# The last token tile of a product-key expert layer with its matrices stationary and its 80 tokens moving

## The diff under test

The last tile's products are turned round. For each half of the 256 output columns, 128 columns of `downT` or `ue` are the stationary operand and the 80 tokens of `actT` or `sil` move; all are plain fp32, without splits. The result has the output columns on the partitions, so each half is copied out of PSUM (the first by ScalarE, the second by VectorE), transposed back by TensorE against the identity, scaled and added to the residual on VectorE, and stored by itself. The first half's transpose stands in the middle of the second half's products. The splitting work for the last tile on ScalarE and VectorE is left out.

```diff
--- before.py
+++ after.py
...
-        w_end = nc.alloc_sbuf_tensor_at("w_end", [128, EX - SPLIT_E, Q * valid(TILES - 1)], F32R, offset=dense_base + 4 * 2 * SPLIT_E * D)
-        ue_end = nc.alloc_sbuf_tensor_at("ue_end", [128, EX, D], F32R, offset=ue_base)
...
+        turned = sb("turned", [128, DC, Q * valid(TILES - 1)])
...
@@ SyncE: the stores @@
+            r = Q * valid(TILES - 1)
+            for k in range(DC):
+                sp.wait_ge(fin_ready, TILES + k)
+                sp.dma_start(out[T - r:T, k * 128:(k + 1) * 128],
+                             fin[0:r, (TILES - 1) % 2, k * 128:(k + 1) * 128]).then_inc(st_out[(TILES - 1) % 2], 16)
...
@@ ScalarE @@
-            for i in range(SPLIT_FROM * FIRST, len(rounds)):
+            for i in range(SPLIT_FROM * FIRST, (TILES - 1) * FIRST):
                 j = rounds[i][0]
                 act.wait_ge(pe_out, j - 1)
                 act.wait_ge(g_ready, i + 1)
                 nc.scalar.copy(of_round(w_hi(j), i), weighted(sil, i)).then_inc(w_top, 1)
-                if j == TILES - 1:
-                    nc.scalar.copy(of_round(w_end, i), weighted_end(sil, i)).then_inc(w_end_top, 1)
-                if j == TILES - 2:
-                    for c in range(2 * (i - n_end + FIRST), 2 * (i - n_end + FIRST) + 2):
-                        nc.scalar.copy(up_part(ue_hi_end, c), up_part(ue[:, SPLIT_E:EX, :], c)).then_inc(end_top, 1)
+
+            act.wait_ge(pe_half, 1)
+            nc.scalar.copy(turned[:, 0, :], ps[:, 4, 0:Q * valid(TILES - 1)]).then_inc(half_out, 1)
@@ VectorE, in the loop over rounds @@
-                if j >= SPLIT_FROM and last:
+                if SPLIT_FROM <= j < TILES - 1 and last:
                     weighted_rest(i)
-                if j == TILES - 1:
-                    dve.wait_ge(w_end_top, i - n_end + 1)
-                    chain(nc.vector.tensor_tensor(weighted_end(sil_r, i), weighted_end(sil, i),
-                                                  of_round(w_end.bitcast(F32), i), ALU.subtract), w_end_rest)
...
-                if i == len(rounds) - 1:
-                    for c in range((EX - SPLIT_E) // 2):
...
-                        chain(nc.vector.tensor_tensor(up_part(ue_end[:, SPLIT_E:EX, :], c), up_part(ue[:, SPLIT_E:EX, :], c),
-                                                      up_part(ue_hi_end.bitcast(F32), c), ALU.subtract), end_rest)
...
-            finish(TILES - 1)
+
+            v = valid(TILES - 1)
+            dve.wait_ge(st_out[(TILES - 1) % 2], 16 * ((TILES - 1) // 2))
+            for k in range(DC):
+                if k == 1:
+                    dve.wait_ge(pe_half, 2)
+                    chain(nc.vector.tensor_copy(turned[:, 1, :], ps[:, 5, 0:Q * v]), half_out)
+                dve.wait_ge(pe_turned, k + 1)
+                own_d = slice(k * 128, (k + 1) * 128)
+                chain(nc.vector.scalar_tensor_tensor(fin[0:Q * v, (TILES - 1) % 2, own_d], ps[0:Q * v, 2 * k, 0:128],
+                                                     1.0 / WSCALE, resid[0:Q * v, TILES - 1, own_d], ALU.mult, ALU.add),
+                      fin_ready)
@@ TensorE @@
...
-                        mm(acc, top_w, top_u, start=False, stop=False)
-                        mm(acc, top_w, ue_end[:, e, :], start=False, stop=False)
-                        last = mm(acc, sil_r[:, e, own], top_u, start=False, stop=(e == EX - 1))
-                        continue
...
-            opened(TILES - 1)
-            experts(TILES - 1, 0, SPLIT_E, n_p)
-            experts(TILES - 1, SPLIT_E, EX, n_p)
+
+            rest = slice((TILES - 1) * 128, T)
+            width = Q * valid(TILES - 1)
+
+            def turned_half(k, lo, hi):
+
+                acc = ps[:, 4 + k, 0:width]
+                for e in range(lo, hi):
+                    last = mm(acc, ue[:, e, k * 128:(k + 1) * 128], sil[:, e, rest], start=False, stop=(e == EX - 1))
+                if hi == EX:
+                    last.then_inc(pe_half, 1)
+
+            def turned_back(k):
+
+                pe.wait_ge(half_out, k + 1)
+                tr(ps[0:width, 2 * k, 0:128], turned[:, k, :], ident).then_inc(pe_turned, 1)
+
+            for k in range(DC):
+                pe.wait_ge(fin_ready, TILES - 2 + k)
+                for c in range(IC):
+                    mm(ps[:, 4 + k, 0:width], downT[:, c, k * 128:(k + 1) * 128], actT[:, c, rest],
+                       start=(c == 0), stop=False)
+                if k == 0:
+                    pe.wait_ge(g_ready, n_p)
+                turned_half(k, 0, EX // 2)
+                if k == 1:
+                    turned_back(0)
+                turned_half(k, EX // 2, EX)
+            turned_back(1)
```

More of the change, by code:

```diff
@@ L123, in vit_tower @@
         downT = sb("downT", [128, IC, D])
-        ue_base = nc.sbuf_base
         ue = sb("ue", [128, EX, D])
@@ L195, in weighted @@
             return of_round(tile[:, 0:SPLIT_E, j * 128:j * 128 + Q * valid(j)], i)
[L197 to L202, removed]
         def up_part(tile, c):
@@ L310, in vit_tower @@
         lg_ready, lg_exp, slots_ready = sem("lg_ready"), sem("lg_exp"), sem("slots_ready")
-        end_top, end_rest, w_end_top, w_end_rest, pe_part = (
-            sem("end_top"), sem("end_rest"), sem("w_end_top"), sem("w_end_rest"), sem("pe_part"))
+        pe_half, half_out, pe_turned = sem("pe_half"), sem("half_out"), sem("pe_turned")
         ue_top, ue_pool, ue_dve, w_top, w_rest = (
@@ L370, in _ @@
                 sp.dma_start(resid[0:r, j, :], h_dram[j * 128:j * 128 + r, :]).then_inc(ld_res, 16)
-            for j in range(TILES):
-                r = Q * valid(j)
+            for j in range(TILES - 1):
                 sp.wait_ge(fin_ready, j + 1)
-                sp.dma_start(out[j * 128:j * 128 + r, :], fin[0:r, j % 2, :]).then_inc(st_out[j % 2], 16)
-            for i in range(2):
-                sp.wait_ge(st_out[i], 16 * len(range(i, TILES, 2)))
+                sp.dma_start(out[j * 128:j * 128 + 128, :], fin[:, j % 2, :]).then_inc(st_out[j % 2], 16)
+            r = Q * valid(TILES - 1)
[3 more added lines that the diff above has]
+                             fin[0:r, (TILES - 1) % 2, k * 128:(k + 1) * 128]).then_inc(st_out[(TILES - 1) % 2], 16)
+            sp.wait_ge(st_out[0], 16 * (TILES // 2 + 2))
+            sp.wait_ge(st_out[1], 16 * (TILES // 2))
         @block.gpsimd
@@ L950, in _ @@
                     build_slots(i + 3)
-                if j >= SPLIT_FROM and not last:
+                if SPLIT_FROM <= j < TILES - 1 and not last:
                     weighted_rest(i)
@@ L1243, in experts @@
                     pe.wait_ge(ue_dve, -(-hi // 2) - POOL_PARTS)
-                if j == TILES - 1 and lo == SPLIT_E:
-                    pe.wait_ge(w_end_rest, len(rounds) - n_end)
                 for e in range(lo, hi):
[L1247 to L1250, removed]
-                        mm(acc, top_w, top_u, start=False, stop=False)
-                        mm(acc, top_w, ue_end[:, e, :], start=False, stop=False)
-                        last = mm(acc, sil_r[:, e, own], top_u, start=False, stop=(e == EX - 1))
-                        continue
                     if j < SPLIT_FROM or e >= SPLIT_E:
@@ L1262, in experts @@
                     last.then_inc(pe_out, 1)
-                elif j == TILES - 2 and lo > 0:
-                    last.then_inc(pe_part, 1)
             def one_hot(n):
```

## The computation

```python
# per token: 4 heads x 8 experts out of E = 4096, found by product keys
ew = jnp.einsum('btd,bthkd->bthk', hidden_states, de)
ew = jax.nn.silu(ew) * jax.nn.softmax(scores, axis=-1)
experts_states = jnp.einsum('bthk,bthkd->btd', ew, ue)
mlp = jax.nn.silu(hidden_states @ w_gate.T) * (hidden_states @ w_up.T) @ w_down.T
return mlp + experts_states          # h = h + this, 592 tokens x 256
```

## The kernel as it stood

| | us |
|---|---|
| time, median of 3 runs (lowest to highest) | 250.26 (248.75 to 250.47) |
| the profiled execution's own time | 248.47 |
| its span | 246.5 |
| busy TensorE matmul (PE) / weight load (PEld) | 224.1 (91%) / 196.7 (80%) |
| busy VectorE (DVE) / ScalarE (ACT) | 189.6 (77%) / 82.0 (33%) |
| chain that ended last: PE / DVE | 48% / 44% of the span |

### Profiler output for the unedited kernel

The page is one execution under the profiler, slowest core; times in us unless marked ns, Lnnn a source line. Parts: engine busy times, 40 slices in busy tenths (PEclk is TensorE's granted clock), DMA queues, the critical chain, the costliest instruction groups (busy, mean ns, idle before and its releaser), DMA issues.

```text
span 246.5 us, 5751 instructions
## 1 busy us (share of the span) xinstructions
PE 224.1 (91%) x2372; PEld 196.7 (80%) x2372; DVE 189.6 (77%) x476; ACT 82.0 (33%) x152; POOL 64.5 (26%) x78
## 2 busy tenths in 40 slices
PE   0897977688988999999999999989999999999995
PEld 0797655577864689999999999878888889898895
DVE  0928379767887699999999999997999889865710
ACT  3801109443565452424234644640011222513000
POOL 5004209124334886416052540140000000000000
PEclk9999999999999999999999999999999999999999
DMA  7990000040001319161126340300000000000000
GB/s 242 389 294 3 0 0 1 3 173 21 22 25 34 93 44 296 48 203 53 45 57 199 104 154 3 98 4 3 0 24 0 3 21 3 3 21 3 1 24 13
DMA packets 14810, 16.80 MB, mean 68 GB/s; under 512 B 848, under 2 KB 13248, under 8 KB 14784
## 3 DMA queue, kind: packets, MB, share of 16 engines
q1 hardware_dynamic: 13776, 15.44, 19.3%
q10 hardware_dynamic: 1008, 0.99, 1.2%
HBM read 15.22 MB, written 1.21 MB: 67 GB/s over the span
## 4 chain that ended last, share of the span: by engine, by line
PE 48%; DVE 44%; issue 3%; ACT 2%; ACTq 1%; POOL 1%; DVEq 0%
PE ps L1256 18%; DVE topi L792 5%; PE ps L987 4%; DVE top L789 4%; PE ps L1062 4%; PE ps L1281 3%; PE ps L1258 3%; DVE big L662 3%; PE ps L1259 2%; PE ps L1260 2%; DVE pick L829 2%; PE ps L1227 2%; DVE big L937 2%; PE ps L1012 2%; DVE besti L809 2%
## 5 line engine op out<-in xcount | busy, mean ns | idle before, releaser
L1256 PE MATMUL ps<-ue,big 128*128 128x256 f32 x192 | 44.5, 385 | 0.7 <-DVE big L937 0.7
L1256 PEld LDWEIGHTS ps<-ue,big 128*128 128x128 f32 x192 | 35.5, 190 | 6.0 <-issue 1.1
L1201 PE MATMUL ps<-hn_hi,de_hi 128*128 128x296 f32 x128 | 38.7, 302 | 0.5 <-ACT big L573 0.5
L1201 PE MATMUL ps<-hn_lo,de_hi 128*128 128x296 f32 x128 | 38.5, 300 | 0.0
L1201 PE MATMUL ps<-hn_hi,de_lo 128*128 128x296 f32 x128 | 38.3, 299 | 0.0
L573 ACT ACTIVATE big<-ps 128x592 f32<-128x592 f32 x32 | 21.1, 666 | 38.5 <-PE ps L1201 38.4
L937 DVE TENSOR_TENSOR big<-ps,big 128x1024 f32<-128x1024 f32 (+1 forms) x19 | 22.7, 1197 | 5.2 <-PE ps L1281 3.7
L1201 PEld LDWEIGHTS ps<-hn_hi,de_hi 128*128 128x128 f32 x128 | 24.1, 188 | 2.1 <-issue 2.1
L1201 PEld LDWEIGHTS ps<-hn_hi,de_lo 128*128 128x128 f32 x128 | 24.2, 189 | 0.0
L590 ACT CAST sil_r<-big 128x512 fp32r<-128x512 f32 (+1 forms) x11 | 6.6, 600 | 52.6 <-DVE big L937 52.6
L1201 PEld LDWEIGHTS ps<-hn_lo,de_hi 128*128 128x128 f32 x128 | 24.0, 188 | 0.0
(11 more groups left out here) (152 smaller groups left out, 494.2 us busy)
## 6 DMA issues: line engine op xcount, KB each, us to landing
de<-in_down_t SPq DMA_DIRECT2D x16, 256.0 KB, 2.9
ue<-in_up_e SPq DMA_DIRECT2D x4, 1024.0 KB, 6.0
big<-in_patches SPq DMA_DIRECT2D x6, 296.0 KB, 5.3
big<-in_w_tok ACTq DMA_DIRECT2D x6, 128.0 KB, 5.5
big<-in_w_qkv SPq DMA_DIRECT2D x1, 768.0 KB, 8.7
h_scratch<-big SPq DMA_DIRECT2D x5, 111.0 KB
downT<-in_wdown_t SPq DMA_DIRECT2D x1, 512.0 KB, 8.6
slots<-in_gate_t SPq DMA_DIRECT2D x1, 512.0 KB, 3.9
```

The costliest lines, as they stand in the source:

```text
L1201: last = mm(ps[:, dense_bank(e) + a, 0:HALF], half[:, (e // 2) % SPLITS, k, own], src[:, k, a * HALF:(a + 1) * HALF], start=(n == 0), stop ...
L1256: last = mm(acc, sil[:, e, own], ue[:, e, :], start=False, stop=(e == EX - 1))
```

## On the chip

The edit cost 1.4% of the run time.

The changed kernel takes 252.72 us as the median of 6 runs (251.73 to 253.87), the kernel before 249.5 us in the 6 runs beside it (248.18 to 250.47). The medians lie 3.2 us apart; the ratio on record is 1.014 with a 95% interval of 1.0093 to 1.0186, which makes the change about 3.5 us slower (0.014 x 249.5).

A forecast was written before the change was run, and what follows sets the result against it. The prediction took TensorE to bound the last tile: 144 records at 0.117 us make 16.8 us against 12.9 (+3.9), plus about 0.5 us of tail, +4.4 us in all, giving 254.7 us, range 250.5 to 257.5.

The forecast's parts named there:

- TensorE alone sets the end, and the deleted splitting gives nothing back: Last token tile, 231.06 to 243.99: the 12.9 us chain of waits stays on TensorE; the deleted ScalarE and VectorE splitting is hidden.
- Two records for each fp32 product, 144 in all, each with its load: Last tile's turned products: 36 plain fp32 products per output half, 72 in all, 144 records, each with its own weight load.
- A load of 128 columns takes about 0.11 us, which a stream of 80 columns cannot hide: Turned products: about 0.11 us of loading per record, no longer hidden under 80 columns streaming in about 0.07 us.
- The 0.228 us taken for a plain record of 256 columns: Plain fp32 records of 256 columns: 0.228 us each (3.65 / 16), so 80 columns would stream in about 0.07 us.
- Each record costs the pitch of the rounded products "with such loads", 0.117 us, 16.8 us in all, +3.9 us: Last tile's 144 records: 0.117 us each, as the rounded products show, 16.8 us against 12.9, +3.9 us.
- The tail grows by about 0.5 us: After the last products: a PSUM copy, a transpose and a second VectorE step, last addition half as wide, about +0.5 us.
- Total +4.4 us, 254.7 us: Whole kernel: products +3.9 us and tail about +0.5 us sum to +4.4 us, predicted 254.7 us.
- a load that hides: Rival for the turned records: 80 columns plus 10 ns, 0.08 us each, products 11.5 us, kernel about 249.4 us; no separate chance.
- load and stream that add up: Rival for the turned records: 0.18 us each, kernel near 263 us; called less likely, no separate chance.

## Afterwards

### Why the prediction was right in its direction and too high in its size

**The main cause.** The changed last tile issues 144 TensorE records, each of which must load 128 stationary columns of fp32, and that load, 0.112 us, sets the pitch, the time from one record to the next; the 80 moving columns would need at most 0.069. So 144 records take 16.12 us, where before 96 rounded records with 256 moving columns at 0.117 us and 8 plain ones at 0.216 took 12.93. It is shown by changing each side alone: with 64 instead of 128 stationary columns the pitch fell from 0.112 to 0.069 us and the stage (the last tile's products) to 10.50 us; with 40 instead of 80 moving columns the pitch stayed at 0.112 us for as long as the clock was full.

The Trainium skill, "TensorE: Matmul & The Clock Gate", section "LDWEIGHTS (loading the stationary operand)", gives a load as the number of columns divided by 1.2, in ns, by which 128 columns come to an estimate of 107 ns. The trace comes near it at full clock, with 112 ns from record to record; at half clock a record took 209 ns, and there the measurement decides.

Point by point:

- *TensorE alone sets the end, and the deleted splitting gives nothing back.* Right. VectorE's work in the stage fell from 4.04 to 0.71 us, and the down products started only 0.17 us earlier: at 230.89 us in the run with 40 moving columns, whose clock was full up to there, against 231.06 before.
- *Two records for each fp32 product, 144 in all, each with its load.* Right, as counted in the profile.
- *A load of 128 columns takes about 0.11 us, which a stream of 80 columns cannot hide.* Right: 0.112 us. It was worked out from the load records (190 and 148 ns for 128 and 80 columns, 0.87 ns a column), and this carries the direction. The 0.228 us taken for a plain record of 256 columns (3.65 / 16) held a start of about 0.2 us; the pitch is 0.216, which leaves the stream of 80 columns at the 0.07 us that the prediction had.
- *Each record costs the pitch of the rounded products "with such loads", 0.117 us, 16.8 us in all, +3.9 us.* The price was misread and came out 0.7 us too high. The rounded products of the last tile load 80 columns each, about 0.07 us by the same 0.87 ns a column, so their 0.117 us was the pace of a stream of 256 columns and no price of a load of 128. That it lies so near 0.112 is luck. The stage measured 16.12 us, +3.19.
- *The tail grows by about 0.5 us.* It grew by 0.51 us through a copy of 0.25, a transpose of 0.32 and an addition of 0.29 us in place of one of 0.42. The end of the span then came 0.17 us sooner after the last addition, which the sum had left out.
- *Total +4.4 us, 254.7 us.* Measured +3.5 us: the pitch makes 0.7 of the 0.9 us between, the end of the span the rest. The forecast also stood on 250.26 us for the kernel before, whose median in the 6 runs beside the result was 249.5; so part of the distance from 254.7 to 252.72 us is no error of the sum.
- *The other ways: a load that hides (80 columns and 10 ns, 0.08 us a record, 249.4 us), or load and stream that add up (0.18 us, 263 us).* Neither occurred. No run shows the 10 ns; with 64 stationary columns a record of 80 columns took 0.069 us in all. In these runs the longer of load and stream set the pitch: 0.216 us with 256 fp32 columns moving, 0.112 with 80 or 40 under 128 stationary ones.

**The two parts of the change.** Plain fp32 with the tokens still stationary took 15.55 us for the stage, 2.62 us more than before, and the kernel 2.6 us more. Turning was to save columns: 80 move instead of 256. But it doubles the records, and each waits for its load, so it came to 16.12 us and a longer tail, 0.9 us more again (0.57 + 0.51 - 0.17). Turning with the split kept, 208 records, had the same 0.112 us pitch at full clock, then lost the clock, and the kernel took 275.11 us.

### What to carry to other kernels

Price a row of products by the larger of two times per record, the stream of its moving columns and the load of its stationary columns, and count the records; both are read from the starts of consecutive records, not from their mean lengths. Swapping operands to move fewer columns pays only down to where the load takes over; here 80 fp32 columns, at most 0.069 us, under a load of 0.112 lay well below it. A form with fewer, longer records may also be the safer one: two kernels with shorter streams under loads of 128 columns lost half of their clock, though why was not tested.

### What the runs showed of the hardware that was not expected

The granted TensorE clock fell from 1.00 to 0.50 under work without a gap. With 40 plain fp32 columns, and with 80 rounded ones, streaming under loads of 128 columns, it fell at about 236.6 and 237.3 us, some 6 us into the stage, with PE and PEld busy 2.00 of 2.00 us ahead of the fall. The pitch then was 0.209 and 0.213 us, so that the load takes nearly twice as long at half the clock. The changed kernel, with 80 plain fp32 columns under the same loads, kept the full clock to its end.

The Trainium skill, "TensorE: Matmul & The Clock Gate", section "What's actually happening", says that the gate is set by how busy the engine has been. In these two runs the busy time of the profile gave no sign of the fall, and the granted clock of the rows decides. What makes the chip lower the clock was not tested.

A shorter fall shows in the profiled execution of after, near 80 us, long before the changed work, and here TensorE had gaps ahead of it (each row: length in us; busy us and count of PE, PEld, DVE, ACT and POOL; granted clock, DMA share, GB/s):

```profile
76.00:78.00 2.00, 1.33 (x26) 0.91 (x26) 1.31 (x4) 1.29 (x4) 0.47 (x3) 0.83 0.04 11
78.00:80.00 2.00, 2.00 (x6) 0.68 (x5) 0.41 (x1) 0.83 (x3) 0.45 (x1) 0.50 0.15 46
80.00:82.00 2.00, 2.00 (x5) 1.02 (x6) 1.92 (x4) 0.00 (x0) 0.82 (x1) 0.81 0.10 23
```

In the profiled execution of before these windows stand at 1.00. The last tile's down products begin at 232.83 us in after against 231.06 before. In the run with 40 moving columns, whose program is the same as that of after up to there and whose clock stood at 1.00 in these windows, they began at 230.89 us, so the fall accounts for the delay.
